# A decoder layer on one core: attention values moved over two PSUM banks at once, shorter scale arithmetic, and four element-wise steps given to POOL

**Profiler page.** One profiled execution on the slowest core, in us unless ns is written; L12 is line 12 of the kernel. 1 busy time (PEld: TensorE's weight loads), 2 busy tenths in 40 slices (PEclk: granted clock), 3 DMA queues, 4 the chain that ended last, 5 costly groups with the idle time before them and its releaser, 6 DMA issues.

```text
span 1996.5 us, 20633 instructions
## 1 busy us (share of the span) xinstructions
PE 1386.2 (69%) x7309; PEld 547.3 (27%) x7309; DVE 1404.8 (70%) x2479; ACT 1039.9 (52%) x1620; POOL 403.5 (20%) x448
## 2 busy tenths in 40 slices
PE   0125646667688777868687868867887868776866
PEld 0011211121144113511243115411441135115115
DVE  3744797778887788779877788788877886494013
ACT  0017402945774468456754577446744675561561
POOL 0033231422131203230323023121322032000000
PEclk9999755688878796979688778978796868697598
DMA  3012011101100202010200120011001000000000
GB/s 118 19 45 66 1 62 35 28 12 58 45 11 1 73 10 46 1 54 28 46 1 33 41 52 4 6 67 37 19 1 66 16 27 1 15 1 1 3 1 3
DMA packets 35399, 57.66 MB, mean 29 GB/s; under 512 B 2984, under 2 KB 27056, under 8 KB 33376
## 3 DMA queue, kind: packets, MB, share of 16 engines
q1 hardware_dynamic: 35296, 56.35, 9.1%
HBM read 42.78 MB, written 13.57 MB: 28 GB/s over the span
## 4 chain that ended last, share of the span: by engine, by line
PE 44%; DVE 32%; ACT 11%; issue 7%; POOL 2%; DMA 2%; SPq 1%; POOLq 0%; ACTq 0%; DVEq 0%
PE ACC L946 11%; DVE PRB L1318 10%; PE S L933 7%; DVE PRB L1236 6%; PE S L874 5%; ACT PRB L603 4%; ACT PRB L540 3%; PE MISC L901 2%; PE ZM L922 2%; PE ZP L922 2%; PE ZM L821 2%; PE S L868 2%; ACT PRB L556 2%; PE MISC L677 2%; PE ACC L821 1%
## 5 line engine op out<-in xcount | busy, mean ns | idle before, releaser
L603 ACT ACTIVATE PRB<-S 128x512 f32<-128x512 f32 (+1 forms) x832 | 463.4, 595 | 369.2 <-PE S L933 368.7
L1236 DVE SCALAR_TENSOR_TENSOR PRB<-PRB,SINKS 128x384 f32<-128x384 f32 x512 | 307.7, 668 | 87.0 <-ACT PRB L556 86.8
L933 PE MATMUL S<-QS,KS 64*128 64x512 bf16 (+1 forms) x832 | 293.8, 433 | 67.2 <-ACT PRB L603 63.5
L1318 DVE TENSOR_REDUCE PRB<-ZP 128x2 f32<-128x802 f32 x256 | 252.8, 988 | 56.7 <-PE ZP L922 54.2
L1318 DVE TENSOR_REDUCE PRB<-ZM 128x2 f32<-128x802 f32 x256 | 252.7, 987 | 30.9 <-PE ZM L922 28.9
L946 PE MATMUL ACC<-PRB,V 128*9 128x512 f32 (+1 forms) x1664 | 261.3, 705 | 0.4
L465 POOL TENSOR_SCALAR_AFFINE_SELECT PRB<-PRB 128x512 f32<-128x512 f32 x256 | 182.6, 746 | 300.8 <-ACT PRB L540 300.8
L556 ACT ACTIVATE PRB<-PRB 128x1536 f32<-128x1536 f32 x128 | 181.7, 1474 | 0.3
L760 PE MATMUL ZP<-QS,KS 64*128 64x512 bf16 x256 | 125.7, 549 | 70.5 <-ACT PRB L540 52.7
L922 PE MATMUL ZP<-KS,QS 64*128 64x401 f16 x512 | 114.6, 393 | 74.6 <-issue 33.9
L540 ACT ACTIVATE PRB<-ZP 128x512 f32<-128x512 f32 x256 | 142.0, 623 | 35.5 <-PE ZP L760 25.1
(11 more groups left out here) (234 smaller groups left out, 1954.1 us busy)
## 6 DMA issues: line engine op xcount, KB each, us to landing
QS<-q_scr SPq DMA_DIRECT2D x32, 384.0 KB
CIN<-in_ctx_t SPq DMA_DIRECT2D x8, 768.0 KB
q_scr<-PRB SPq DMA_DIRECT2D x8, 768.0 KB, 3.6
KS<-k_scr SPq DMA_DIRECT2D x16, 312.0 KB
k_scr<-KT SPq DMA_DIRECT2D x8, 416.0 KB, 2.4
KS<-k_scr SPq DMA_DIRECT2D x16, 208.0 KB
KS<-k_scr SPq DMA_DIRECT2D x32, 96.0 KB
KS<-k_scr SPq DMA_DIRECT2D x16, 104.0 KB
```

Of the source, the lines that this page charges most:

```text
L603: act.activation(PR2[0:n, u % 8, :], S[u % 2][0:n, :], ACT.Exp).then_inc(sem["sexp"], 1)
L933: pe.matmul(S[u % 2][0:n, :], KS2[half(kv % 2), b % 2, kv // 2, n4 * P:n4 * P + n], QS2[half(kv % 2), b % 2, kv // 2, :, :].rearrange("p g ...
L1236: ins = dve.scalar_tensor_tensor(out=v, in0=v, scalar=SINKS[:, NH * br + h:NH * br + h + 1], in1=v, op0=ALU.is_ge, op1=ALU.mult)
L1318: dve.tensor_reduce(out=MPAIR.rearrange("p t (r x) c -> p t r x c", r=2)[:, t, :, 2 * n + g, c], in_=bank2[:, :, 0:MCOLS], axis=AX.X, op=A ...
```

**Starting point.**

| what | before |
|---|---|
| time, median of 3 runs | 1986.01 us (1976.1 to 1990.7) |
| profiled execution, its time and its span | 1998.2 us, 1996.5 us |
| PE matmul busy | 1386.2 us (69%), 7309 instructions |
| DVE busy | 1404.8 us (70%), 2479 instructions |
| ACT busy | 1039.9 us (52%), 1620 instructions |
| POOL busy | 403.5 us (20%), 448 instructions |
| mean granted clock of TensorE | 0.808 of full speed |
| chain that ended last | PE 44%, DVE 32%, ACT 11%, issue 7%, POOL 2%, DMA 2% |

**Computes.**

```python
def layer(x, ctx):                      # x (8, 256, 128), ctx (8, 1601, 128)
    x = layernorm(x + attention1(x))    # 64 query heads (4 branches x 16), head width 8
    x = layernorm(x + attention2(x, ctx))
    return layernorm(x + experts(x))    # shared SwiGLU + one routed expert of 8

# attention1
q, k = rope(x @ W_Q + b_Q), rope(x @ W_K + b_K);  v = x @ W_V + b_V
w = softplus(q k^T / sqrt(8) / |k|), causal;  w = w * sigmoid(pi/sqrt(3) * w)
w = where(w < sink, 0, w);  total = sum(w) + sink + 1e-6
out = (w @ v + sink * v_null) / total
y = mean over branches of (out @ W_O + W_O_bias)

# attention2: every projection is a bit_linear
def bit_linear(x, w):
    xn = x * rsqrt(mean(x^2) + 1e-6)
    scale = 127 / max(max|xn|, 1e-5)
    xq = clip(round(xn * scale), -128, 127) / scale
    return xq @ ternary(w).T
# softmax over 1601 context rows, then a layer norm with gamma and beta, then bit_linear
```

**Modification.**

- `ACC` and the second half of `ZM` become neighbouring banks (`AV2`), and the two token halves change places in them. One DVE copy of 128x1024 replaces two of 128x512, and one pass of `normalise` divides both halves, with one reciprocal and one product. The transposes of the first half now wait for the copy of both.
- `quant_scales` has five steps, the factor that followed it folded in, in place of six and one more. The normalisation with gamma and beta takes four fused steps in place of two products of halves and two whole ones.
- DVE writes the cosine and sine parts of the queries; POOL adds them (`rotate_queries`). POOL also adds the bias to the residual (`add_bias`) and multiplies the context with its scale (`scale_context`), which DVE did.
- The step `c0` (the two reductions over the context) comes ahead of `x6d`, and POOL splits the queries (`split_queries`) after it has scaled the context; before, it did so ahead of that.

```diff
            "ln3", "x3", "n1", "x3d", "x4", "xb", "n2", "x4d", "x5", "n3", "p1", "x5d", "out3", "x6", "n4", "p2",
-           "x6d", "x7", "x7d", "c0", "c1", "c2")
+           "c0", "x6d", "x7", "x7d", "c1", "c2")
...
-    xT_ps=1, xT_sb=1, kproj=1, vproj=1, qproj=4, qproj_read=4, v1_ready=1,
+    xT_ps=1, xT_sb=1, kproj=1, vproj=1, qproj=4, qproj_read=4, qrot=4, v1_ready=1,
...
-    av1=4, av1_sb=8, nat1=8, nat1_read=8, ctxT_ps=2, ctxT_sb=2, y1=1,
+    av1=4, av1_sb=4, nat1=8, nat1_read=4, ctxT_ps=2, ctxT_sb=2, y1=1,
...
-    dve_prep=11, dve_xb=2, dve_nat=24, dve_ln1=6, dve_ctx=9, dve_q=14, dve_m=3, dve_o=27, dve_route=6, dve_ln3=6,
+    xb=1, dve_prep=7, dve_nat=12, dve_ln1=6, cscale=1, cscaled=1, dve_ctx=6, dve_q=12, dve_m=3, dve_o=25, dve_route=6, dve_ln3=6,
...
-        ZM = ctx.enter_context(nc.psum_tensor("ZM", [P, 2, 512], F32))
+        ZMA = ctx.enter_context(nc.psum_tensor("ZMA", [P, 3, 512], F32))
+        ZM = ZMA[:, 0:2, :]
         Z = (ZP[:, 0, :], ZP[:, 1, :], ZM[:, 0, :])
-        M = ZM[:, 1, :]
+        M, ACC = ZMA[:, 1, :], ZMA[:, 2, :]
+        AV2 = ZMA[:, 1:3, :]
         S = [bank(f"S{i}") for i in range(2)]
-        ACC = bank("ACC")
         MISC = bank("MISC")
-        AVB = (ACC, M)
+        AVB = (M, ACC)
...
             def split_queries(b):
                 link = Chain(pool, sem, "pool_q", b)
-                pool.wait_ge(sem["qproj_read"], at("qproj_read", b, 4))
+                pool.wait_ge(sem["qrot"], at("qrot", b, 4))
...
+            def rotate_queries(b, br):
+                pool.wait_ge(sem["qproj_read"], at("qproj_read", b, br + 1))
+                pool.tensor_tensor(QR[:, :, br, :], QR[:, :, br, :],
+                                   TB[:, br % 2, :].rearrange("p (h t) -> p h t", h=TH),
+                                   ALU.add).then_inc(sem["qrot"], 1)
+
+            def scale_context(b):
+                pool.wait_ge(sem["cscale"], at("cscale", b, 1))
+                pool.tensor_tensor(CIN[:], CIN[:], bcast(CST[:, 6, :], D), ALU.mult).then_inc(sem["cscaled"], 1)
+
+            def add_bias(b):
+                pool.wait_ge(sem["x_in"], at("x_in", b, 16))
+                if b:
+                    pool.wait_ge(sem["ln1_var"], at("ln1_var", b - 1, 1))
+                pool.tensor_tensor(XB[:], XIN[:], BMEAN[:].unsqueeze(1).to_broadcast([P, TH, D]),
+                                   ALU.add).then_inc(sem["xb"], 1)
+
             pool.wait_ge(setup_done, 1)
+            add_bias(0)
+            for br in range(BR):
+                rotate_queries(0, br)
             square_context(0)
+            split_queries(0)
             quantise_context(0)
-            split_queries(0)
+            scale_context(0)
             split_keys(0)
             split_context_keys(0)
             for i in range(B + 2):
...
                     rsqrt(i, LST[:, 3, :], LST[:, 2, :], None, "ln1_var", "ln1_rstd")
                     rsqrt(i, QST[:, 2, :], QST[:, 1, :], D * 1e-6, "qn_ms", "qn_r")
                 if i + 1 < B:
+                    add_bias(i + 1)
                     square_context(i + 1)
+                    rotate_queries(i + 1, 0)
+                    rotate_queries(i + 1, 1)
                     quantise_context(i + 1)
+                    rotate_queries(i + 1, 2)
+                    rotate_queries(i + 1, 3)
+                    scale_context(i + 1)
                     split_queries(i + 1)
...
-                        pe.wait_ge(sem["nat1_read"], at("nat1_read", b, 2 * g))
+                        pe.wait_ge(sem["nat1_read"], at("nat1_read", b, g))
                     if g == 0 and b:
                         pe.wait_ge(sem["mT_sb"], at("mT_sb", b - 1, 1))
                     if g == 0 and b >= 2:
                         pe.wait_ge(sem["o2_sb"], at("o2_sb", b - 2, 2))
                 for h in range(4 * g, 4 * g + 4):
                     c = 32 * (h % 4)
-                    last = pe.matmul((ACC, M, M)[j][c:c + DH + 1, :], V1[:, (0, 0, 1)[j], h, :],
+                    last = pe.matmul((M, ACC, ACC)[j][c:c + DH + 1, :], V1[:, (0, 0, 1)[j], h, :],
                                      PRB[:, h % 8, j, :, :].rearrange("p b t -> p (b t)"),
                                      start=j < 2, stop=j != 1)
                 if j == 2:
                     last.then_inc(sem["av1"], 1)
 
             def rows_of_heads(b, g, t):
-                pe.wait_ge(sem["av1_sb"], at("av1_sb", b, 2 * g + t + 1))
+                pe.wait_ge(sem["av1_sb"], at("av1_sb", b, g + 1))
                 transposes(AVB[t], [O1[:, t, ts(n)] for n in range(BR)], identF[:]).then_inc(sem["nat1"], 1)
 
             def context_heads(b):
+                pe.wait_ge(sem["nat1_read"], at("nat1_read", b, 4))
                 for t in range(TH):
-                    pe.wait_ge(sem["nat1_read"], at("nat1_read", b, 7 + t))
                     transposes(AVB[t], [CTX[:, t, n, :] for n in range(BR)], identF[:]
...
-            def quant_scales(link, stats, root):
-
-                link(dve.tensor_tensor(stats[:, 5, :], stats[:, 0, :], stats[:, root, :], ALU.mult))
-                link(dve.tensor_scalar(stats[:, 5, :], stats[:, 5, :], ROOT_D, 1e-5, ALU.mult, ALU.max))
+            def quant_scales(link, stats, root, gain):
+
+                link(dve.scalar_tensor_tensor(out=stats[:, 5, :], in0=stats[:, 0, :], scalar=ROOT_D,
+                                              in1=stats[:, root, :], op0=ALU.mult, op1=ALU.mult))
+                link(dve.tensor_scalar(stats[:, 5, :], stats[:, 5, :], 1e-5, None, ALU.max))
                 link(dve.reciprocal(stats[:, 6, :], stats[:, 5, :]))
-                link(dve.tensor_tensor(stats[:, 6, :], stats[:, 6, :], stats[:, root, :], ALU.mult))
-                link(dve.tensor_scalar(stats[:, 6, :], stats[:, 6, :], 127.0 * ROOT_D, None, ALU.mult))
-                link(dve.tensor_scalar(stats[:, 7, :], stats[:, 5, :], 1.0 / 127.0, None, ALU.mult))
+                link(dve.scalar_tensor_tensor(out=stats[:, 6, :], in0=stats[:, 6, :], scalar=127.0 * ROOT_D,
+                                              in1=stats[:, root, :], op0=ALU.mult, op1=ALU.mult))
+                link(dve.tensor_scalar(stats[:, 7, :], stats[:, 5, :], gain, 1.0 / 127.0, ALU.mult, ALU.mult))
 
             link = {}
 
-            def rope(psum, bias_a, bias_b, dst, done):
+            def rope(psum, bias_a, bias_b, cos_part, sin_part, done):
                 chain = link["prep"]
-                chain(dve.scalar_tensor_tensor(out=TB[:, 0, :], in0=psum[:, 0:T], scalar=bias_a, in1=COS[:],
-                                               op0=ALU.add, op1=ALU.mult))
-                chain(dve.scalar_tensor_tensor(out=TB[:, 1, :], in0=psum[:, T:2 * T], scalar=bias_b,
-                                               in1=SIN[:], op0=ALU.add, op1=ALU.mult))
-                cos_part, sin_part = TB[:, 0, :], TB[:, 1, :]
-                if len(dst.shape) == 3:
-                    cos_part, sin_part = (v.rearrange("p (h t) -> p h t", h=TH) for v in (cos_part, sin_part))
-                ins = dve.tensor_tensor(dst, cos_part, sin_part, ALU.add)
+                for part, cols, bias, table in ((cos_part, slice(0, T), bias_a, COS),
+                                                (sin_part, slice(T, 2 * T), bias_b, SIN)):
+                    src, table = psum[:, cols], table[:]
+                    if len(part.shape) == 3:
+                        src, table = (v.rearrange("p (h t) -> p h t", h=TH) for v in (src, table))
+                    last = dve.scalar_tensor_tensor(out=part, in0=src, scalar=bias, in1=table,
+                                                    op0=ALU.add, op1=ALU.mult)
+                    if part is cos_part or not done:
+                        chain(last)
                 if done:
-                    ins.then_inc(sem[done], 1)
-                else:
-                    chain(ins)
+                    last.then_inc(sem[done], 1)
 
             def rotate_inputs(b, k):
 
                 if k == 0:
-                    xb = Chain(dve, sem, "dve_xb", b)
-                    dve.wait_ge(sem["x_in"], at("x_in", b, 16))
-                    for t in range(TH):
-                        xb(dve.tensor_tensor(XB[:, t, :], XIN[:, t, :], BMEAN[:], ALU.add))
...
+                    pass
                 elif k == 1:
                     link["prep"] = Chain(dve, sem, "dve_prep", b)
                     dve.wait_ge(sem["kproj"], at("kproj", b, 1))
-                    rope(XBANK, BKA[:], BKB[:], KR[:], None)
+                    rope(XBANK, BKA[:], BKB[:], KR[:], TB[:, 0, :], None)
+                    link["prep"](dve.tensor_tensor(KR[:], KR[:], TB[:, 0, :], ALU.add))
...
+                    if br >= 2:
+                        dve.wait_ge(sem["qrot"], at("qrot", b, br - 1))
+                    rope(XBANK, BQA[:, br:br + 1], BQB[:, br:br + 1], QR[:, :, br, :],
+                         TB[:, br % 2, :].rearrange("p (h t) -> p h t", h=TH), "qproj_read")
...
```

(64 more changed lines are left out.)

**Outcome.** Run time went down by 2.8%.

The kernel after the change takes 1926.04 us (median of 4 runs, 1919.39 to 1933.82); the kernel before took 1981.05 us beside it (median of 4 runs, 1975.92 to 1990.7). The ratio is 0.9718, with a 95% interval of 0.9653 to 0.9784. It is faster by 55 us; the forecast was 1941 us.

A forecast was written before the change was run, and what follows sets the result against it. It took DVE to limit the first attention and DVE's context work to hold PE at the hand-over. 4.5 + 0.5 + 1.5 + 0.3 = 6.8 us a pass, times seven 48, less about 3 at the start: 1941 us, range 1917 to 1968.

The forecast's parts named there:

- The forecast of the hand-over: Between passes: context ready before the queries land, DVE's first maxima some 6 us earlier, 4.5 us a pass gained.
- A step inside that term: Hand-over: reductions (1.88 us each) fall where DVE has gaps, scales take 1.3 us, rounding 1.11; context ready at about 1086.
- The two-bank copies and divisions: First attention: about 0.8 us a group saved, less about 0.6 us as first transposes wait for both banks; 0.5 us a pass.
- The shorter tail: Second attention's tail: its serial chain loses two steps of 0.47 us and some 0.5 us of the affine part; 1.5 us a pass.
- The rotary sums given to POOL: Query rotation: the sums lie mostly in gaps, so moving them gains 0.3 us a pass.
- The start: Start of the kernel: about 3 us lost, as POOL splits the first queries ahead of the context's root.
- The way to a slower kernel (2010 us): POOL's new work delays the query transfer 3 us a pass, later transposes cost 2 us, hand-over gain fails; slower by over 1%: 0.04.

The follow-up runs named there:

- the order alone: Kernel before with `c0` ahead of `x6d` and POOL's splitting of the queries held back until the quantised context is written: 1918.56 us, ratio 0.9764.
- the splitting late alone: Kernel before with POOL's splitting of the queries held back until the quantised context is written, `c0` left after `x7d`: 1944.05 us, ratio 0.9750.

**Why the prediction was right, and where its terms were off.**

**The main cause.** The time fell by 55 us because POOL's splitting of the next sequence's queries (four steps, 6.3 us together) no longer runs beside and ahead of the last steps of DVE on the second attention's context. Holding that splitting back until the context is written, with nothing else changed, gave a ratio of 0.9750 (0.9656 to 0.9845); the whole change has 0.9718 (0.9653 to 0.9784); and the whole change with the old order restored, all fused steps and all of POOL's new work kept, has 1.0018 (0.9972 to 1.0063). The mechanism can be read in two places. Before, seven scale steps of DVE over 13 columns took 6.3 us beside POOL's splitting; with POOL quiet they took 1.3 us. And DVE's first maximum, which came 6.2 to 6.8 us after PE could start the 64 pairs of maxima, now comes 0.6 us after it. The Trainium skill, page "SBUF — State Buffer", section "Who interferes with whom", says that VectorE and GpSimd share a pair of SBUF ports under an exclusive lock. A VectorE instruction in a mode that uses both ports, or one with two inputs in SBUF against a GpSimd instruction that reads SBUF, contends for it; one side has it for its whole instruction and the other is blocked; and on this chip a reduction never contends. By that rule the steps of 1.70 and 2.17 us are waits for POOL's instructions of 2.13 us, and the traces agree: the reductions over 1664 columns took 1.88 us with POOL quiet, and 1.88 to 1.89 us at the start of the changed kernel, where they run beside its splitting.

**The forecast of the hand-over (4.5 us a pass) had the right mechanism and was too small.** The hand-over runs from the issue of the transfer that takes the second attention's queries to DRAM (the query transfer) to the start of the maxima. The forecast said that the context would be ready before these queries have come back, that DVE would take its first maxima some 6 us earlier, and that the transfer hides the rest. Measured from the query transfer to the end of the maxima, the part fell from 91.2 to 91.4 us in three middle passes and from 96.2 or 96.3 us in the other three to 84.4 to 85.3 us, 60.4 us in all over the launch where the forecast has 31.5 (seven times 4.5). What it put at nothing is the granted clock. The traces divide the 6.9 us between a pass before (91.35 us) and one after (84.44 us), at DVE's fifth and ninth maximum; first before, from the query transfer to the fifth maximum and from there to the ninth:

```profile
1292.57:1313.17 20.60, 11.04 (x58) 2.65 (x56) 18.25 (x19) 7.17 (x14) 12.99 (x9) 0.75 0.24 78
1313.17:1321.17 8.00, 6.46 (x31) 1.56 (x30) 3.87 (x5) 4.08 (x7) 0.00 (x0) 0.50 0.24 92
```

and after:

```profile
1242.34:1258.84 16.50, 9.96 (x58) 2.93 (x58) 8.95 (x16) 7.62 (x14) 12.52 (x9) 0.79 0.15 44
1258.84:1264.14 5.30, 3.67 (x30) 1.16 (x30) 3.84 (x5) 3.62 (x7) 1.55 (x3) 1.00 0.45 158
```

(The columns are length, busy time and instructions of PE, PEld, DVE, ACT and POOL, granted clock, DMA share, GB/s.) To the fifth maximum the pass after is 4.1 us shorter, near the 4.5 forecast. Over the next four it gains another 2.7 us: PE's matmuls, 31 and 30 of them, take 6.46 us at a granted clock of 0.50 (the lower of its two levels, 1.2 GHz) and 3.67 us at 1.00. From the ninth maximum on the two passes keep their distance to 0.1 us. The passes of 96 us before are the same as those of 91 us up to the ninth maximum; from there to the 29th, with the same 121 matmuls, first in a pass of 96 us and then in one of 91 us:

```profile
1106.22:1134.02 27.80, 23.87 (x121) 4.48 (x120) 20.90 (x28) 13.58 (x25) 2.63 (x2) 0.66 0.12 46
1321.17:1344.07 22.90, 17.90 (x121) 3.83 (x120) 20.66 (x29) 13.67 (x25) 2.64 (x2) 0.96 0.14 56
```

So their 5 us more are time at the lower clock. They make 15 of the 60.4 us. With the old order restored the six passes took 91.4 to 92.9 us with none of 96 us among them, so those 15 us can't be put down to the change with certainty. Across the kernels that were run, a first maximum 4.3 to 4.7 us late cost 3.4 us in most passes, one 5.2 to 6.0 us late 4.5 us, and one 6.2 to 7.4 us late 7 us. What sets the granted clock in these stretches isn't shown.

**A step inside that term failed.** The forecast put DVE's two reductions over the context, moved ahead of the last two rotations, into gaps of DVE, and had the context ready 2 us before the queries have come back. They are not wholly in gaps: the third rotation, which came 2.9 us ahead of the query transfer's issue before, now comes 0.1 us ahead of it. The scale steps took 1.70 us and not 1.3, one of them 0.73 us beside a rotary sum on POOL. And the rounding took 1.83 us in place of the 1.11 us forecast, because POOL starts its splitting in the same moment; with the splitting held back behind the rounding it took 1.03 us. The context was ready between 0.2 us before and 0.7 us after PE could start, and not 2 us before. The early reductions turned out not to be needed: with POOL's splitting held back alone, and the reductions in their old place, the part took 84.4 us as well.

**The two-bank copies and divisions (forecast 0.5 us a pass, 3.5 us in all) brought nothing that could be seen.** With them alone undone the ratio was 0.9723 (0.9613 to 0.9832), the same as with them, though the interval is far wider than 3.5 us. In the profiles, one execution of each kernel, DVE's work in the first attention fell by 2.2 us a pass with them, and the pass was 0.9 us longer at the same granted clock of 0.81; each of the other middle passes was longer too, by 0.4 to 2.4 us. One copy of both banks takes 1.22 us where two took 0.68 us each, but the first transpose now waits for all of it. The chain of waits of the kernel after, start and length in us:

```profile
961.02 1.14 DVE PR L1292
962.21 0.66 PE ZMA L705 x4
```

In the kernel before, the copy's share of the chain at this place was 0.61 us. The forecast had this cost about right (0.6 us) and the saving against it too high.

**The shorter tail (forecast 1.5 us a pass) brought 0.2 us.** The chain of the second attention's tail, from POOL's root for the second layer norm to its root for the third, took 13.16 us before and 12.92 us after. The two scale steps are gone (0.55 us each), but the steps behind them moved under the causal masks that POOL writes for the first attention. DVE's timeline before:

```profile
1177.27 0.74 DVE L1367 TENSOR_TENSOR ON<-ON,BET 128x256 f32<-128x256 f32 x1
...
1184.08 0.43 DVE L1376 TENSOR_TENSOR QSQ<-ON,OST 128x256 f32<-128x256 f32 x1
1184.54 0.29 DVE L1377 TENSOR_SCALAR OQB<-QSQ 128x256 bf16<-128x256 f32 x1
```

and after:

```profile
1126.10 1.43 DVE L1400 SCALAR_TENSOR_TENSOR ON<-ON,OST,BET 128x128 f32<-128x128 f32 x2
...
1132.42 0.81 DVE L1409 TENSOR_TENSOR QSQ<-ON,OST 128x256 f32<-128x256 f32 x1
1133.26 0.60 DVE L1410 TENSOR_SCALAR OQB<-QSQ 128x256 bf16<-128x256 f32 x1
```

The fused step with beta takes 1.43 us for both halves where the whole one took 0.74, the product 0.81 for 0.43, the rounding 0.60 for 0.29. POOL works through six masks here, and before, the last two steps ran just behind them. In the last two sequences, where POOL has no masks left, the same chain took 10.72 us before and 10.17 us after: 0.55 us, with the product at 0.42 or 0.43 us and the rounding at 0.29 us in both. So even without masks the term was a third of its forecast, and the masks take more than half of that third. This is read from the traces; no kernel was run without the masks. The rotary sums given to POOL (forecast 0.3 us a pass) were not measured apart.

**The start.** The forecast had a loss of 3 us there. Instead the first query transfer comes 5.3 us earlier (258.88 to 253.60). POOL does split the first queries ahead of the context's root, as was said, and DVE waits 5.8 us for that root, but the four rotations follow each other in 3.17 us and not in 3.63, and the scale steps run without POOL beside them.

**The way to a slower kernel (2010 us) didn't come about.** Its condition was that POOL's new work delays the query chain by 3 us a pass. POOL's squaring of the context stalls DVE there in both kernels and by the same length: before, a scale step over 2 columns took 2.92 us in five of seven passes and a rotary sum 2.91 us in the other two; after, it is a scale step of 2.89 us in all seven. First attention and projections took 950.4 us in sum before and 944.3 after.

The mechanism was right, but that the sum came out near is in part luck: 45 us were forecast (48 less 3 at the start) and 55 measured, because the largest term was too small and the small ones too large.

**What to carry to other kernels.**

Before counting instructions of VectorE, look at what GpSimd runs beside them: a step over 13 columns that takes 2.17 us in one place and 0.23 us in another is a wait, and moving GpSimd's long work behind the last such step gave nearly the whole gain, where fusing steps and giving others to GpSimd without moving it gave none. Price a delayed hand-over at several items of the next stage and with its granted clock: here a first maximum 6.1 us late was 4.1 us at the fifth and 6.8 us at the ninth. Two copies made into one save little if the consumer could start on the first.

**What the runs showed of the hardware that wasn't expected.**

- The wait between VectorE and GpSimd goes both ways: POOL's subtraction over 1024 columns took 2.12 to 2.13 us where DVE had only short steps, and 2.78 us where DVE's rounding of 1664 columns was in its way. The rounding itself took 1.03 us with POOL quiet, 1.10 in the kernel before, and 1.83 us where it began 0.08 us after the start of a POOL cast of 1.03 us.
- With the same 692 matmuls after the last maxima, the kernels took between 181.6 us (granted clock 0.88, the order alone) and 203.7 us (0.71, the splitting late alone) for it, 196.3 us (0.77) before and 202.8 us (0.72) after the whole change. So one profiled span says little about a difference of 20 us. In the whole change's own profile this part is 6.5 us longer than before. Nothing in these runs says what sets that clock.
